# Two-layer graph network on one core: the second layer's first logits reach all partitions through DRAM instead of TensorE and ScalarE

## The chip, the core and the metric

The kernel runs on one core of a Trainium2 chip. The metric is device time in microseconds (us), from start to end of one execution; lower is better. All times of stretches and single instructions come from one profiled execution, whose span runs from the first to the last instruction.

## What is computed

The input is `x` (1250 nodes by 1024), 41250 edges and the weights of two layers. The first is a relational graph convolution over normalised rows. The second is a graph attention layer, and the change lies there. Of the reference this matters:

```python
def _L1_gnn_ref(x, W, a, src, dst):
    N = x.shape[0]
    d = W.shape[1]
    h = x @ W
    a_l, a_r = (a[0, :d], a[0, d:])
    al = h @ a_l
    ar = h @ a_r
    e = jnp.exp(-jax.nn.leaky_relu(al[src] + ar[dst], negative_slope=NEG_SLOPE))
    rowsum = jax.ops.segment_sum(e, src, num_segments=N)
    h_prime = jax.ops.segment_sum(e[:, None] * h[dst], src, num_segments=N)
    h_prime = h_prime / (rowsum[:, None] + EPS)
    return jax.nn.elu(h_prime)
...
h = jnp.maximum(_layernorm(x, axis=-1), 0.0)
x = x + _L1_gnn_ref(h, L1_gnn_W, L1_gnn_a, src, dst)
```

Every node has two logits, a first (`al`, for the node whose sum is formed) and a second (`ar`, for the neighbour). The kernel keeps no edge list for this layer: it has a matrix of edge counts, so for 125 nodes it forms the score of every pair of nodes, weighs it with the count, and multiplies the matrix of weights with `h`.

## The kernel before, in words

The 1250 nodes are ten tiles of 125 rows, nodes on partitions. All engines run instruction lists that were written out by hand; the order in the code is the order on the engine, and semaphores with absolute counts join the engines. `data(t)` is the count by which tile t is done; `pipeline(...)` runs stages over the tiles with a lag each.

The second layer has two phases. In the first (`second_layer` on each engine, from about 240 to 361 us) TensorE (`pe`) forms `h = x @ W` tile by tile: eight transposes of the normalised tile (`transposed2`, L1594), then 48 products (`products2`, L1608 to L1610; each number is split in a high and a low part, so there are three products for each). VectorE (`dve`) takes both logits of the tile from the product in PSUM (`dots`, L1159), writes them to `dot[b]` and copies them to `logits[node, 0 or 1, tile]` (L1162). ScalarE (`act`) and VectorE then write the high and low parts of `h`.

The score of a pair needs the first logits of a tile of 125 target nodes along the free dimension, the same on every partition: the tile `al_b` (125 partitions by 1250). Before, they came there so: at the end of `products2(t)` TensorE transposes a broadcast of `dot` of tile t-1 into PSUM (`broadcast`, L1618), and ScalarE copies the 125x125 result into `al_b` (`broadcast_out`, L692), where tile t holds 125 columns side by side. Tile 9's transpose and copy come later, inside the products of attention tile 0.

In the second phase (361 to 503 us), for each tile of target nodes, VectorE adds the first logits of `al_b` to the second logits (`added`, L1190, 125x1250; for tile 0 `first_scores`, L1172, in a piece of 1000 and one of 250), applies the slope (L1195), ScalarE the exponential (L696), VectorE the counts (L1199), ScalarE rounds to the high part (L701), VectorE subtracts for the low part (`low_part`, L1203, which signals `att_lo_rdy`). TensorE waits for that signal and runs 60 products for the tile (`weighted`, L1627 to L1629); one more transpose (L1622) carries the row sums, which GpSimd (`pool`) adds up. VectorE scales the result and adds the residual (`result`, L1216 to L1231). VectorE's order at the start of the phase is: scores of tile 0's last part, `added(1)`, `added(2)`, `low_part(1)`, `result(0)`, then in each step `scores(t)`, `weights(t-1)` (whose last step is the low part) and `result(t-2)`.

SyncE (`sp`) issues nearly all transfers in one list. After the last load of `x1t` it waits for the low part of `h` of tile 9 (L413), loads the residual rows `xr` of tiles 0 and 1, and then stores and loads by turns.

Of the kernel before, what the change touches and what calls it, by code (L numbers as in the profile page):

```python
# [5 lines left out]
def rgcn_gat_kernel(nc, x, src, dst, edge_type, ln_weight, w_rel, w_root, conv_bias, wo_weight, w_gat, a_gat, out):  # L6

    F32, R32, BF16, F16 = mybir.dt.float32, mybir.dt.float32r, mybir.dt.bfloat16, mybir.dt.float16
# [3 lines left out]
    N, D = x.shape  # L12
# [34 lines left out]
    FH = F // 2  # L47
    FB = F + FH + 1
    AHEAD = 4
    BAND = 112  # L50
    FP = F + 2
    CB = T + 1
# [6 lines left out]
    def data(t):  # L59
        return t + 1 + CREDIT  # L60

    def room(t):
        return t + 1
# [19 lines left out]
    def dots_done(t):  # L83
        return 2 * t + 2
# [22 lines left out]

    list_dram = nc.dram_tensor("list_scratch", [LISTED], F32, kind="Internal").ap()
    spans_dram = nc.dram_tensor("spans_scratch", [SPANS, SPAN], F32, kind="Internal").ap()
    xh_dram = nc.dram_tensor("xh_scratch", [N, D], F32, kind="Internal").ap()  # L110
    x1_dram = nc.dram_tensor("x1_scratch", [N, D], F32, kind="Internal").ap()
    row = lambda ap, t: ap[bass.ds(t * T, T), :]
# [2 lines left out]
    with ctx:  # L115
# [134 lines left out]
        def columns(adj, b, g):  # L250
# [4 lines left out]
            res_rdy zeros consts more_consts sd_rdy ssq_rdy rm_rdy hT_hi_rdy g_act win_out c_used e_rdy yT_hi_rdy  # L255
            g1_rdy gT_hi_rdy h_act att_e att_hi_rdy m_rdy asum_rdy sum_step el_rdy r_ps msgpad var_rdy rstd_rdy hT_ps wraw_hi rms_rdy
            table_rdy x_used hot_used s_ps c_ps wo_hi_rdy yT_ps rs2_rdy sd2_rdy wg_hi_rdy rstd2_rdy h_ps
            al_ps al_rdy att_v att_p p_ps rinv_rdy bn_rdy rs_rdy hT_lo_rdy g_dve win_lo deg_rdy inv_rdy
            z1_rdy zz_rdy y_rdy yT_lo_rdy bn2_rdy mv2_rdy gT_lo_rdy att_u att_lo_rdy den_rdy rr_rdy dchain
            last_in list_rdy list_out spans_out xlist_in picks_rdy rows_rdy span_rdy win_in wkeyp_rdy found_rdy total_rdy win_16 sum_16 zero_used zero_out x1_half o_half hot_ready x_ready dot_rdy  # L260
            bias_rdy ident_rdy half_hT half_hi half_lo logit_rdy first_u first_v first_e first_p first_hi first_lo sum_rdy""".split() + ["ticks"]
# [27 lines left out]
        def _(sp):  # L289
# [105 lines left out]
            for t in range(4, TILES):  # L395
                load_x1(t, t % 2)

            sp.wait_ge(S["h_dve"], data(TILES - 1))

            def out_room(t, b):  # L400
# [2 lines left out]
            def load_xr(t, b):  # L403
                sp.wait_ge(S["out_done"][b], out_room(t, b))
                move(xr[b], row(x1_dram, t), ("xr_in", b))
# [7 lines left out]
                sp.sem_inc(S["out_done"][b], 64)  # L413
            load_xr(0, 0)
            load_xr(1, 1)
            for t in range(TILES):
                store(t, t % 2)
                if t + 2 < TILES:
                    load_xr(t + 2, t % 2)
# [79 lines left out]
        def _(act):  # L499
            A = nc.scalar  # L500
            for n in ("sd_rdy", "h1_rdy", "ssq_rdy", "rm_rdy", "hT_hi_rdy", "g_act", "c_used", "e_rdy",
                      "yT_hi_rdy", "sd2_rdy", "g1_rdy", "gT_hi_rdy", "h_act", "att_e", "att_hi_rdy", "al_rdy"):
                act.sem_inc(S[n], CREDIT)
            act.sem_inc(S["el_rdy"], 2 * CREDIT)
            act.sem_inc(S["win_out"], NG)
# [177 lines left out]
            def projected(t, b, d):  # L683
                act.wait_ge(S["dot_rdy"], dots_done(t))
                A.copy(h_hi[:, bass.ds(t, 1), :].rearrange("p o (h n) -> p (o h) n", h=2),  # L685
                       ps[0:T, 4 + 2 * b:6 + 2 * b, :]).then_inc(S["h_act"], 1)
                if not (t == 0):
                    broadcast_out(t - 1, 1 - b, 2 + (1 - b))

            def broadcast_out(t, b, n):  # L690
                act.wait_ge(S["al_ps"], data(t))
                A.copy(al_b[:, bass.ds(t * T, T)], bank(n, T, T)).then_inc(S["al_rdy"], 1)  # L692

            def weighed(t, b, d):
                act.wait_ge(S["att_v"], data(t))
# [14 lines left out]
            def second_layer():  # L710
                pipeline((normed2, 0), (lambda t, b, d: transposed2(t, b, d) if t >= 2 else None, 1), (projected, 2), steps=(2, TILES))
                transposed2(TILES - 1, 1, TILES // 2 - 1)
                back_to_exp()
                act.wait_ge(S["first_v"], 1)
                A.activation(att0[:, 0:EARLY], att0[:, 0:EARLY], ACT.Exp, scale=-1.0).then_inc(S["first_e"], 1)
                projected(TILES - 2, 0, TILES // 2 - 1)
                act.wait_ge(S["first_p"], 1)
                A.copy(att0_hi[:, 0:EARLY], att0[:, 0:EARLY]).then_inc(S["first_hi"], 1)
                projected(TILES - 1, 1, TILES // 2 - 1)

                act.wait_ge(S["att_v"], data(0))
                A.activation(att0[:, EARLY:TILES], att0[:, EARLY:TILES], ACT.Exp, scale=-1.0).then_inc(S["att_e"], 1)
                act.wait_ge(S["att_p"], data(0))
                A.copy(att0_hi[:, EARLY:TILES], att0[:, EARLY:TILES]).then_inc(S["att_hi_rdy"], 1)
                weighed(1, 1, 0)
                split_att(1, 1, 0)
                broadcast_out(TILES - 1, 1, 3)
                weighed(2, 0, 1)
                normalised(0, 0, 0)
                pipeline((weighed, 0), (split_att, 1), (normalised, 2), steps=(3, TILES + 1))  # L730
# [86 lines left out]
        def _(dve):  # L817
# [334 lines left out]
            def dots(t, b):  # L1152
                dve.wait_ge(S["h_ps"], data(t))
                dve.wait_ge(S["a_in"], 32)
                halves = lambda ap: ap.rearrange("p (h n) -> p h n", h=2)
                hps = ps[0:T, 4 + 2 * b:6 + 2 * b, :]
                dve.wait_ge(S["al_ps"], room(t))
                for s in range(2):
                    V.tensor_tensor_reduce(out=halves(h_lo[:, TILES - 1, :]), in0=hps, in1=halves(a_b[:, s, :]), scale=1.0, scalar=0.0,  # L1159
                                                  op0=ALU.mult, op1=ALU.add, accum_out=dot[b][:, s:s + 1]).then_inc(S["dot_rdy"], 1)  # L1160
                    dve.wait_ge(S["dot_rdy"], 2 * t + s + 1)
                V.tensor_copy(logits[:, :, bass.ds(t, 1)], dot[b][:].unsqueeze(2)).then_inc(S["logit_rdy"], 1)  # L1162

            def projected_low(t, b):
# [3 lines left out]
                V.tensor_tensor(low, hps,  # L1168
                                h_hi[:, bass.ds(t, 1), :].bitcast(F32).rearrange("p o (h n) -> p (o h) n", h=2), ALU.subtract).then_inc(S["h_dve"], 1)

            def first_scores(lo, hi, u, n, v):
                V.tensor_tensor(att0[:, lo:hi], al_b[:, 0:T].unsqueeze(1).broadcast_to([T, hi - lo, T]),  # L1172
                                logits[:, 1, lo:hi].unsqueeze(2).broadcast_to([T, hi - lo, T]), ALU.add).then_inc(S[u], 1)
                dve.wait_ge(S[u], n)
                V.scalar_tensor_tensor(att0[:, lo:hi], att0[:, lo:hi], SLOPE, att0[:, lo:hi], ALU.mult, ALU.max).then_inc(S[v], 1)
# [9 lines left out]
            def added(t, b):  # L1185
                if t >= 3:
                    dve.wait_ge(S["att_lo_rdy"], room(t))
                    dve.wait_ge(S["asum_rdy"], room(t))
                dve.wait_ge(S["al_rdy"], data(t))
                V.tensor_tensor(att[b][:], al_b[:, bass.ds(t * T, T)].unsqueeze(1).broadcast_to([T, TILES, T]),  # L1190
                                logits[:, 1, :].unsqueeze(2).broadcast_to([T, TILES, T]), ALU.add).then_inc(S["att_u"], 1)

            def sloped(t, b):
# [38 lines left out]
            def second_layer():  # L1232
# [1 line left out]
                         steps=(2, TILES))  # L1234
                transposed2(TILES - 1, 1, TILES // 2 - 1)
                dve.wait_ge(S["gT_ps"], data(TILES - 1))
                dve.wait_ge(S["al_rdy"], data(0))
                dve.wait_ge(S["logit_rdy"], data(TILES - 3))
                first_scores(0, EARLY, "first_u", 1, "first_v")
                dots(TILES - 2, 0)  # L1240
# [103 lines left out]
        @block.tensor  # L1344
        def _(pe):
            M = nc.tensor
            for n in ("hT_ps", "g_ps", "s_ps", "yT_ps", "o_ps", "gT_ps", "h_ps", "al_ps", "r_ps"):
                pe.sem_inc(S[n], CREDIT)
            pe.sem_inc(S["p_ps"], 2 * CREDIT)
            pe.sem_inc(S["c_ps"], 3 * CREDIT)  # L1350
# [246 lines left out]
            def products2(t, b, d):  # L1597
                pe.wait_ge(S["gT_lo_rdy"], data(t))
                pe.wait_ge(S["h_dve"], room(t))
                if t < 2:  # L1600
                    pe.wait_ge(S["x1_rdy"], data(TILES - 2 + t))
                for n, k in enumerate(ORDER):
                    if t == 0:
                        pe.wait_ge(S["wg_rdy"], n + 2)
                    for h in range(2):
                        cut = slice(HALF * h, HALF * (h + 1))
                        to, hi, lo = ps[0:T, 4 + 2 * b + h, :], gT_hi[b][:, k, :], gT_lo[b][:, k, :]
                        M.matmul(to, hi, wg[k][:, 0, cut], start=n == 0, stop=False)  # L1608
                        M.matmul(to, hi, wg[k][:, 1, cut], start=False, stop=False)  # L1609
                        last = M.matmul(to, lo, wg[k][:, 0, cut], start=False, stop=n == KT - 1)  # L1610
                last.then_inc(S["h_ps"], 1)
                if t > 0:
                    broadcast(t - 1, 1 - b, 2 + (1 - b))

            def broadcast(t, b, n):
                pe.wait_ge(S["dot_rdy"], dots_done(t))
                pe.wait_ge(S["al_rdy"], room(t))
                M.transpose(bank(n, T, T), dot[b][:, 0:1].broadcast_to([T, T]), ident[0:T, 0:T]).then_inc(S["al_ps"], 1)  # L1618
            def row_sum(t, b):
                pe.wait_ge(S["asum_rdy"], data(t))  # L1620
                pe.wait_ge(S["rinv_rdy"], room(t))
# [20 lines left out]
            def second_layer():  # L1642
# [4 lines left out]
                    for h, ends in enumerate(pieces(0)):  # L1647
                        weighted(0, att0_hi, att0_lo, s, h, ends)
                pe.wait_ge(S["h_dve"], data(TILES - 1))
                broadcast(TILES - 1, 1, 3)  # L1650
                pe.wait_ge(S["att_lo_rdy"], data(0))
                for h, ends in enumerate(pieces(0)):
                    for s in range(EARLY, TILES):
# [87 lines left out]
```

## Time and profile before

| | us |
|---|---|
| three runs | 509.08, 509.80, 509.88 (median 509.80) |
| the profiled execution | 509.78 |
| its span | 508.0 |
| TensorE matmul busy | 491.1 (97%) |
| TensorE weight load busy | 422.6 (83%) |
| VectorE busy | 371.9 (73%) |
| ScalarE busy | 227.7 (45%) |
| GpSimd busy | 79.5 (16%) |
| granted TensorE clock, mean | 0.997 |

Busy time of TensorE is no peak rate, since matmuls overlap: a product of 512 columns is shown as 0.39 us long, and the next one starts 0.23 us after it. What one instruction costs the engine is read from the distance between starts, not from its duration. Of VectorE and ScalarE the durations may be added.

### The profile page before, as it was taken

The numbers are of one execution on the slowest core, as the hardware profiler recorded it, in microseconds if no ns is written. First come the engines' busy times: TensorE is split into PE (matmuls) and PEld (weight loads), VectorE is DVE, ScalarE is ACT, GpSimd is POOL, SyncE is SP. The second block draws the span as 40 slices with busy tenths as digits, with TensorE's granted clock in tenths as the row PEclk, the third lists the DMA queues.
The fourth block names the chain that finished last, engine by engine and source line by source line (L and its number), as shares of the span: only waits on it lengthen the run. The fifth ranks groups of instructions, "written<-read, shape, count | busy, mean of one in ns | idle before, by whom it ended". The sixth has DMA issues, their size and how long they took to land.

```text
span 508.0 us, 7735 instructions
## 1 busy us (share of the span) xinstructions
PE 491.1 (97%) x2953; PEld 422.6 (83%) x2953; DVE 371.9 (73%) x636; ACT 227.7 (45%) x383; POOL 79.5 (16%) x81
## 2 busy tenths in 40 slices
PE   3999999999999999999999999999999999999995
PEld 2889989989889999998788888888888878888785
DVE  4846885599899999988855555556598877877624
ACT  5865443426866666669622223333133322322211
POOL 1372313100000000002000000000073333332300
PEclk9999999999999999999999999999999999999998
DMA  9872263504013234238911111000033322222211
GB/s 263 226 244 82 81 206 119 143 10 115 2 47 115 83 116 128 83 123 310 302 43 42 41 46 53 23 1 0 1 81 89 94 82 73 69 82 81 82 43 45
DMA packets 22186, 49.15 MB, mean 97 GB/s; under 512 B 4798, under 2 KB 10709, under 8 KB 22018
## 3 DMA queue, kind: packets, MB, share of 16 engines
q1 hardware_dynamic: 20879, 44.66, 29.7%
q0 software_dynamic: 1264, 3.93, 2.2%
q8 instruction: 26, 0.43, 0.4%
q14 instruction: 17, 0.14, 0.1%
HBM read 33.05 MB, written 16.85 MB: 98 GB/s over the span
## 4 chain that ended last, share of the span: by engine, by line
PE 86%; DVE 5%; DMA 4%; ACT 3%; issue 1%; SPq 0%; DVEq 0%; ACTq 0%
PE ps L1359 11%; PE ps L1627 9%; PE ps L1629 9%; PE ps L1628 9%; PE ps L1524 9%; PE ps L1608 7%; PE ps L1609 7%; PE ps L1610 7%; PE ps L1428 4%; PE ps L1447 2%; DMA xt<-xh_scratch 2%; DMA x_scratch<-xt 1%; PE ps L1594 1%; PE ps L1580 1%; PE ps L1409 1%; PE ps L1582 1%
## 5 line engine op out<-in xcount | busy, mean ns | idle before, releaser
L1627 PE MATMUL ps<-h_hi,att_hi 125*125 125x512 f32 (+1 forms) x190 | 73.6, 387 | 0.0
L1628 PE MATMUL ps<-h_lo,att_hi 125*125 125x512 f32 (+1 forms) x190 | 72.7, 382 | 0.0
L1629 PE MATMUL ps<-h_hi,att_lo 125*125 125x512 f32 (+1 forms) x190 | 72.6, 382 | 0.0
L1608 PE MATMUL ps<-wg,gT_hi 128*125 128x512 f32 x160 | 64.0, 400 | 0.7 <-DVE wg L1115 0.7
L1609 PE MATMUL ps<-wg,gT_hi 128*125 128x512 f32 x160 | 63.1, 395 | 0.0
L1610 PE MATMUL ps<-wg,gT_lo 128*125 128x512 f32 x160 | 63.1, 394 | 0.0
L1524 PE MATMUL ps<-msg_hi,adj_hi 125*125 125x288 f32 x180 | 50.3, 304 | 0.7 <-issue 0.7
L1524 PE MATMUL ps<-msg_lo,adj_hi 125*125 125x286 f32 x180 | 45.9, 295 | 0.0
L708 ACT ACTIVATE em<-ps,rinv 125x512 f32<-125x512 f32 (+1 forms) x21 | 14.0, 669 | 63.1 <-DVE hp L1225 63.1
L1629 PEld LDWEIGHTS ps<-h_hi,att_lo 125*125 125x125 f32 x190 | 35.3, 186 | 8.0
L1627 PEld LDWEIGHTS ps<-h_hi,att_hi 125*125 125x125 f32 x190 | 35.3, 186 | 7.9
L1628 PEld LDWEIGHTS ps<-h_lo,att_hi 125*125 125x125 f32 x190 | 35.3, 186 | 7.5
L1359 PE MATMUL ps<-w_hi,hT_hi 128*125 128x430 f32 x112 | 40.7, 364 | 0.4 <-DVE hT_lo L936 0.4
L1359 PE MATMUL ps<-w_hi,hT_lo 128*125 128x430 f32 x112 | 40.2, 359 | 0.0
L1359 PE MATMUL ps<-w_lo,hT_hi 128*125 128x430 f32 x112 | 40.0, 358 | 0.0
L1159 DVE CUSTOM_DVE_ANT_0 h_lo<-ps,a_b 125x1024 fp32r<-125x1024 f32 x20 | 24.5, 1225 | 20.0 <-PE ps L1610 19.6
L1608 PEld LDWEIGHTS ps<-wg,gT_hi 128*125 128x125 f32 x160 | 29.7, 186 | 8.5 <-DVE wg L1115 1.5
L1610 PEld LDWEIGHTS ps<-wg,gT_lo 128*125 128x125 f32 x160 | 29.7, 186 | 7.2
L1609 PEld LDWEIGHTS ps<-wg,gT_hi 128*125 128x125 f32 x160 | 29.7, 186 | 6.8
L685 ACT CAST h_hi<-ps 125x1024 fp32r<-125x1024 f32 x10 | 10.1, 1014 | 54.1 <-DVE dot L1159 54.1
L1524 PEld LDWEIGHTS ps<-msg_hi,adj_hi 125*125 125x125 f32 x180 | 33.4, 186 | 1.1 <-issue 0.9
L613 ACT CAST adj_hi<-ps 125x500 fp32r<-125x500 f32 x45 | 26.7, 592 | 14.0 <-PE ps L1428 13.7
(218 smaller groups left out, 1081.7 us busy)
## 6 DMA issues: line engine op xcount, KB each, us to landing
xt<-in_x SPq DMA_DIRECT2D x10, 448.0 KB
xh_scratch<-xt SPq DMA_DIRECT2D x10, 448.0 KB
xt<-xh_scratch SPq DMA_DIRECT2D x10, 448.0 KB
x_scratch<-xt SPq DMA_DIRECT2D x10, 448.0 KB
x1t<-x_scratch SPq DMA_DIRECT2D x10, 448.0 KB
xr<-x_scratch SPq DMA_DIRECT2D x10, 448.0 KB
out_x<-xr SPq DMA_DIRECT2D x19, 224.0 KB
wg_raw<-in_L_gnn_W POOLq DMA_DIRECT2D x7, 512.0 KB, 7.7
```

The source lines that it names most:

```text
L613: A.copy(columns(adj_hi, b, g), bank_of).then_inc(S["win_out"], 1)
L708: A.activation(em[b][:, first:end], heads(b, h, (first, end)), ACT.Exp, scale=rinv[b][:, 0:1]).then_inc(S["el_rdy"], 1)
L1159: V.tensor_tensor_reduce(out=halves(h_lo[:, TILES - 1, :]), in0=hps, in1=halves(a_b[:, s, :]), scale=1.0, scalar=0.0, op0=ALU.mult, op1=AL ...
L1359: last = M.matmul(out, lhsT, rhs, start=(n == 0), stop=(n == len(terms) - 1))
L1428: last = M.matmul(win_bank(n, x), srcs, wide, start=c == 0, stop=c == SLOTS - 1)
L1524: last = M.matmul(*product, start=(s == 0 and n == 0), stop=(end and n == 1), skip_group_check=True)
L1608: M.matmul(to, hi, wg[k][:, 0, cut], start=n == 0, stop=False)
L1609: M.matmul(to, hi, wg[k][:, 1, cut], start=False, stop=False)
L1610: last = M.matmul(to, lo, wg[k][:, 0, cut], start=False, stop=n == KT - 1)
L1627: M.matmul(to, hi[:, s, :], h_hi[:, s, cut], start=s == 0, stop=False)
L1628: M.matmul(to, hi[:, s, :], h_lo[:, s, cut], start=False, stop=False)
L1629: return M.matmul(to, lo[:, s, :], h_hi[:, s, cut], start=False, stop=s == TILES - 1)
```

## The change

The ten transposes and the ten copies are gone, and with them the semaphores `al_ps` and `al_rdy`. In their place SyncE stores the first logits from `logits` to a DRAM scratch of 1250 numbers and loads them back with every partition reading the same run. This is done in two groups, tiles 0 to 6 (`AL_FIRST = 7`) and tiles 7 to 9. A partition stores its logits of the whole group in one run, so in DRAM and in `al_b` the numbers lie node by node: the logits of one tile are no longer side by side, but 7 numbers (28 bytes) apart in the first group, and 3 numbers (12 bytes) apart in the second. `al_of(t)` is the view of tile t with that step, and `first_scores` and `added` read it.

```diff
+    AL_FIRST = 7
...
+    al_dram = nc.dram_tensor("al_scratch", [N], F32, kind="Internal").ap()
...
+            def store_al(first, end):
+                sp.wait_ge(S["logit_rdy"], data(end - 1))
+                sp.dma_start(al_dram[first * T:end * T].rearrange("(n t) -> n t", n=T), logits[:, 0, first:end]).then_inc(S["al_out"], 16)
+
+            def load_al(n, first, end):
+                sp.wait_ge(S["al_out"], 16 * n)
+                sp.dma_start(al_b[:, first * T:end * T],
+                             al_dram[first * T:end * T].partition_broadcast(T)).then_inc(S["al_in"], 16)
+            store_al(0, AL_FIRST)
+            load_al(1, 0, AL_FIRST)
+            store_al(AL_FIRST, TILES)
             sp.wait_ge(S["h_dve"], data(TILES - 1))
...
             load_xr(0, 0)
             load_xr(1, 1)
+            load_al(2, AL_FIRST, TILES)
...
-                if not (t == 0):
-                    broadcast_out(t - 1, 1 - b, 2 + (1 - b))
-
-            def broadcast_out(t, b, n):
-                act.wait_ge(S["al_ps"], data(t))
-                A.copy(al_b[:, bass.ds(t * T, T)], bank(n, T, T)).then_inc(S["al_rdy"], 1)
...
-                broadcast_out(TILES - 1, 1, 3)
...
-                dve.wait_ge(S["al_ps"], room(t))
...
+            def al_of(t):
+                first, end = (0, AL_FIRST) if t < AL_FIRST else (AL_FIRST, TILES)
+                return al_b[:, first * T:end * T].rearrange("p (n t) -> p t n", t=end - first)[:, t - first]
+
             def first_scores(lo, hi, u, n, v):
-                V.tensor_tensor(att0[:, lo:hi], al_b[:, 0:T].unsqueeze(1).broadcast_to([T, hi - lo, T]),
+                V.tensor_tensor(att0[:, lo:hi], al_of(0).unsqueeze(1).broadcast_to([T, hi - lo, T]),
                                 logits[:, 1, lo:hi].unsqueeze(2).broadcast_to([T, hi - lo, T]), ALU.add).then_inc(S[u], 1)
...
-                dve.wait_ge(S["al_rdy"], data(t))
-                V.tensor_tensor(att[b][:], al_b[:, bass.ds(t * T, T)].unsqueeze(1).broadcast_to([T, TILES, T]),
+                dve.wait_ge(S["al_in"], 16 if t < AL_FIRST else 32)
+                V.tensor_tensor(att[b][:], al_of(t).unsqueeze(1).broadcast_to([T, TILES, T]),
                                 logits[:, 1, :].unsqueeze(2).broadcast_to([T, TILES, T]), ALU.add).then_inc(S["att_u"], 1)
...
-                dve.wait_ge(S["al_rdy"], data(0))
+                dve.wait_ge(S["al_in"], 16)
...
-                if t > 0:
-                    broadcast(t - 1, 1 - b, 2 + (1 - b))
-
-            def broadcast(t, b, n):
-                pe.wait_ge(S["dot_rdy"], dots_done(t))
-                pe.wait_ge(S["al_rdy"], room(t))
-                M.transpose(bank(n, T, T), dot[b][:, 0:1].broadcast_to([T, T]), ident[0:T, 0:T]).then_inc(S["al_ps"], 1)
...
-                broadcast(TILES - 1, 1, 3)
```

On SyncE's queue, before, between the last load of `x1t` (rows to be normalised) and the first store of the output; `xr` are the residual rows, `x_scratch` the rows in DRAM, and the names behind `waits` are semaphores:

```order
L292 DMA x1t<-x_scratch 112x1024 [waits x1_out1,gT_ps]
L292 DMA x1t<-x_scratch 13x1024
L292 DMA xr<-x_scratch 112x1024 [waits h_dve,out_done0]
L292 DMA xr<-x_scratch 13x1024
L292 DMA xr<-x_scratch 112x1024 [waits out_done1]
L292 DMA xr<-x_scratch 13x1024
L292 DMA out_x<-xr 112x512 [waits res_rdy]
```

The same place after (its line numbers are those of the changed kernel):

```order
L294 DMA x1t<-x_scratch 112x1024 [waits x1_out1,gT_ps]
L294 DMA x1t<-x_scratch 13x1024
L402 DMA al_scratch<-logits 125x7 [waits logit_rdy]
L406 DMA al_b<-al_scratch 125x875 [waits al_out]
L402 DMA al_scratch<-logits 125x3 [waits logit_rdy]
L294 DMA xr<-x_scratch 112x1024 [waits h_dve,out_done0]
L294 DMA xr<-x_scratch 13x1024
L294 DMA xr<-x_scratch 112x1024 [waits out_done1]
L294 DMA xr<-x_scratch 13x1024
L406 DMA al_b<-al_scratch 125x375 [waits al_out]
L294 DMA out_x<-xr 112x512 [waits res_rdy]
```

Three transfers stand ahead of the loads of `xr` now, and one behind them, ahead of the first store of the output.

On TensorE, before, at the end of the last tile's `x @ W` (weights `wg`, high and low part `gT_hi` and `gT_lo` of the normalised rows) and the start of the attention products:

```order
L1609 MATMUL ps<-wg,gT_hi 125x512
L1610 MATMUL ps<-wg,gT_lo 125x512
L1618 MATMUL ps<-ident,dot 125x125 [waits al_rdy,dot_rdy]
L1627 MATMUL ps<-h_hi,first_att_hi 125x512 [waits first_lo,h_dve]
L1628 MATMUL ps<-h_lo,first_att_hi 125x512
L1629 MATMUL ps<-h_hi,first_att_lo 125x512
```

And after:

```order
L1619 MATMUL ps<-wg,gT_hi 125x512
L1620 MATMUL ps<-wg,gT_lo 125x512
L1630 MATMUL ps<-h_hi,first_att_hi 125x512 [waits first_lo,h_dve]
L1631 MATMUL ps<-h_lo,first_att_hi 125x512
L1632 MATMUL ps<-h_hi,first_att_lo 125x512
```

One transpose less stands between the two blocks; the same holds at nine other places. VectorE runs the same instructions in the same order as before.

## Rows read from the trace of the kernel before

**Rows 1.** The page: busy share of TensorE, and the chain that ended last.

```profile
PE 491.1 (97%) x2953; PEld 422.6 (83%) x2953; DVE 371.9 (73%) x636; ACT 227.7 (45%) x383; POOL 79.5 (16%) x81
PE 86%; DVE 5%; DMA 4%; ACT 3%; issue 1%; SPq 0%; DVEq 0%; ACTq 0%
```

**Rows 2.** Busy time by engine in two stretches of the second layer (start:end, length, engines).

```profile
255.00:360.00 105.00, 105.00 (x490) 85.55 (x489) 60.30 (x109) 32.28 (x51) 0.00 (x0) 1.00 0.11 30
360.00:480.00 120.00, 120.00 (x524) 96.19 (x523) 95.24 (x118) 35.66 (x39) 40.68 (x38) 1.00 0.25 73
```

**Rows 3.** All transposes of L1618: durations, first and last start.

```profile
L1618 PE MATMUL ps<-ident,dot x10: 270/272/272, 265.8 to 372.8; 125*125 125x125 f32 x10
```

**Rows 4.** Timeline of TensorE, without and with L1618 (start us, us, engine, line).

```profile
240.59 1.02 PE L1594 MATMUL ps<-ident,x1t 125*128 125x125 f32 x8
...
241.68 0.40 PE L1609 MATMUL ps<-wg,gT_hi 128*125 128x512 f32 x1
...
265.81 0.27 PE L1618 MATMUL ps<-ident,dot 125*125 125x125 f32 x1
265.92 1.02 PE L1594 MATMUL ps<-ident,x1t 125*128 125x125 f32 x8
...
267.01 0.39 PE L1609 MATMUL ps<-wg,gT_hi 128*125 128x512 f32 x1
```

**Rows 5.** ScalarE's copies into al_b, all of them.

```profile
L692 ACT COPY al_b<-ps 125x125 f32<-125x125 f32 x10 | 2.7, 267 | 0.1
```

**Rows 6.** Timeline of SyncE's queue: a store to DRAM, and the load that waits for it.

```profile
147.82 0.76 SPq L292 DMA_DIRECT2D x_scratch<-xt  x2
151.00 0.75 SPq L292 DMA_DIRECT2D xt<-xh_scratch  x2
```

**Rows 7.** Line L475: seven loads of 512 KB, time from issue to landing.

```profile
DMA to landing us min/median/max: 5.4/7.7/12.1
```

**Rows 8.** Timeline of VectorE: tile 6's logits, tile 0's first scores, tile 8's logits.

```profile
328.98 0.17 DVE L1162 COPY logits<-dot 125x2 f32<-125x2 f32 x1
...
344.38 1.19 DVE L1172 TENSOR_TENSOR first_att<-al_b,logits 125x1000 f32<-125x1000 f32 x1
...
350.61 1.22 DVE L1159 CUSTOM_DVE_ANT_0 h_lo<-ps,a_b 125x1024 fp32r<-125x1024 f32 x1 [3.80 <-PE ps L1610]
```

**Rows 9.** ScalarE by line and shape: writes side by side, and writes 1152 bytes apart (L562).

```profile
L718 ACT CAST first_att_hi<-first_att 125x1000 fp32r<-125x1000 f32 x1 | 1.0, 1030 | 0.1
...
L724 ACT CAST first_att_hi<-first_att 125x250 fp32r<-125x250 f32 x1 | 0.4, 403 | 1.3 <-DVE first_att L1179 1.3
...
L562 ACT CAST msg_hi<-ones 125x20 fp32r<-125x20 f32 x1 | 0.2, 228 | 0.0
```

**Rows 10.** Timeline of VectorE from the last tile's logits to tile 2's low part.

```profile
361.79 1.22 DVE L1159 CUSTOM_DVE_ANT_0 h_lo<-ps,a_b 125x1024 fp32r<-125x1024 f32 x1 [5.08 <-PE ps L1610]
...
365.32 1.45 DVE L1190 TENSOR_TENSOR att<-al_b,logits 125x1250 f32<-125x1250 f32 x1
...
371.66 1.66 DVE L1190 TENSOR_TENSOR att<-al_b,logits 125x1250 f32<-125x1250 f32 x1
373.24 1.71 DVE L1203 TENSOR_TENSOR att_lo<-att,att_hi 125x1250 fp32r<-125x1250 f32 x1
...
382.45 1.45 DVE L1190 TENSOR_TENSOR att<-al_b,logits 125x1250 f32<-125x1250 f32 x1
...
388.08 1.46 DVE L1203 TENSOR_TENSOR att_lo<-att,att_hi 125x1250 fp32r<-125x1250 f32 x1 [1.31 <-ACT att_hi L701]
```

**Rows 11.** Timeline of TensorE: the first attention product of tile 1 and of tile 2.

```profile
375.77 0.47 PE L1627 MATMUL ps<-h_hi,att_hi 125*125 125x512 f32 x1
...
389.85 0.40 PE L1627 MATMUL ps<-h_hi,att_hi 125*125 125x512 f32 x1
```

**Rows 12.** Timeline of VectorE and TensorE: tile 3's low part and first product.

```profile
400.20 1.46 DVE L1203 TENSOR_TENSOR att_lo<-att,att_hi 125x1250 fp32r<-125x1250 f32 x1 [1.31 <-ACT att_hi L701]
...
403.87 0.40 PE L1627 MATMUL ps<-h_hi,att_hi 125*125 125x512 f32 x1
```

More of the change, by code:

```diff
@@ L257, in rgcn_gat_kernel @@
             table_rdy x_used hot_used s_ps c_ps wo_hi_rdy yT_ps rs2_rdy sd2_rdy wg_hi_rdy rstd2_rdy h_ps
-            al_ps al_rdy att_v att_p p_ps rinv_rdy bn_rdy rs_rdy hT_lo_rdy g_dve win_lo deg_rdy inv_rdy
+            al_out al_in att_v att_p p_ps rinv_rdy bn_rdy rs_rdy hT_lo_rdy g_dve win_lo deg_rdy inv_rdy
             z1_rdy zz_rdy y_rdy yT_lo_rdy bn2_rdy mv2_rdy gT_lo_rdy att_u att_lo_rdy den_rdy rr_rdy dchain
@@ L501, in _ @@
             for n in ("sd_rdy", "h1_rdy", "ssq_rdy", "rm_rdy", "hT_hi_rdy", "g_act", "c_used", "e_rdy",
-                      "yT_hi_rdy", "sd2_rdy", "g1_rdy", "gT_hi_rdy", "h_act", "att_e", "att_hi_rdy", "al_rdy"):
+                      "yT_hi_rdy", "sd2_rdy", "g1_rdy", "gT_hi_rdy", "h_act", "att_e", "att_hi_rdy"):
                 act.sem_inc(S[n], CREDIT)
@@ L1346, in _ @@
             M = nc.tensor
-            for n in ("hT_ps", "g_ps", "s_ps", "yT_ps", "o_ps", "gT_ps", "h_ps", "al_ps", "r_ps"):
+            for n in ("hT_ps", "g_ps", "s_ps", "yT_ps", "o_ps", "gT_ps", "h_ps", "r_ps"):
                 pe.sem_inc(S[n], CREDIT)
```

## The prediction

> **What bounds the kernel now.** I read the busy shares and the chain of waits first: TensorE is busy 97% of the span, and 86% of the chain that ended last lies on it [rows 1]. The busy time by stretches then shows that this holds without a gap in both phases of the second layer: TensorE is busy in all 105 us from 255 to 360 and in all 120 us from 360 to 480 [rows 2]. So whatever leaves TensorE's list in this layer is gained, and ScalarE's work (32 of 105 us, 36 of 120 us) is worth nothing by itself. VectorE has air on average (60 of 105, 95 of 120 us). The average hides one place, which the timelines show: after the last tile's `x @ W`, VectorE runs with hardly a pause from 361.79 us to 388 us, except for 1.31 us in which it waits for ScalarE [rows 10], and what it makes there is what TensorE takes next. Tile 1's low part ends at 373.24 + 1.71 = 374.95 us [rows 10], and TensorE's first product with it starts at 375.77 [rows 11]: 0.82 us to spare. Tile 2's ends at 388.08 + 1.46 = 389.54, and TensorE starts on it at 389.85: 0.31 us to spare. Tile 3's ends at 401.66, needed at 403.87 [rows 12]: 2.2 us, and it grows from there. The change touches TensorE's list on one side, and on the other an operand of the additions that stand in this stretch of VectorE.
>
> **TensorE loses ten transposes.** The trace gives 0.27 us for one [rows 3], but matmuls overlap, so I compare distances. From the start of a block of eight transposes to the second product behind it is 241.68 - 240.59 = 1.09 us without L1618 and 267.01 - 265.92 = 1.09 us with it; L1618 itself stands 0.11 us ahead of its block [rows 4]. So each costs 0.11 us of TensorE, ten cost 1.1 us. Eight stand before the last tile's product ends, and bring that end, and all that VectorE starts from it, 0.88 us forward. The other two stand between that end and the first product of tile 1, and only bring forward by 0.22 us the moment at which TensorE asks for VectorE's results: the spare at tile 2 is then 0.31 - 0.22 = 0.09 us.
>
> **ScalarE loses ten copies** of 0.27 us, 2.7 us in all [rows 5]. None is waited for in the stretch above, so I cost this at nothing.
>
> **SyncE gets four transfers.** The first store waits for tile 6's logits, which VectorE has at 328.98 + 0.17 = 329.15 us [rows 8]; SyncE has nothing queued until the loads of `xr` behind the last tile. The trace has no store of 28 bytes from each partition. The nearest row is a store of a whole tile, from whose issue to the issue of the load that waits for it 3.2 us pass [rows 6]. The load of 437 KB I take at the 7.7 us of loads of 512 KB, at most their 12.1 us [rows 7]. `al_b` is then there at 329.15 + 3.2 + 7.7 = 340.1 us, at the latest at 344.5. VectorE first asks for it at 344.38, and is idle for 3.80 us before the next logits at 350.61 [rows 8], so this is hidden. What queues behind VectorE's wait is its whole list, first ScalarE's exponential for tile 0; that cover is used up if the load lands some 4 us past 344.4. The second store ends its wait with tile 9's logits, ahead of the signal for which the loads of `xr` wait anyway. The second load stands behind them, is asked for only by tile 7's scores, more than 40 us later, and delays no store of the output, since none is ready yet. All this costs nothing.
>
> **VectorE reads the logits with a step.** Its instructions are the same in number, order and size. But the first logits of tiles 0 to 6 now lie 28 bytes apart. No row of VectorE shows such an operand, so I bound it. From below: nothing, if every element still takes its 1.04 ns (1250 elements of L1190 take 1.45 us [rows 10], 1000 of L1172 take 1.19 us [rows 8], so 0.26 us for 250). From above: VectorE's own time per element doubles, 1.04 ns more. The nearest row is one of ScalarE, a write of 20 numbers that lie 1152 bytes apart [rows 9]. ScalarE's writes of numbers side by side take (1030 - 403) / 750 = 0.836 ns per element and 194 ns fixed; 20 elements would take 211 ns, and this one takes 228, so 17 / 20 = 0.85 ns more per element, twice the time. It is another engine, a write and a short one, so its fixed part could be off by as much; still it is the only row with numbers far apart, and I take its 0.85 ns.
>
> The Trainium skill has two statements on this, which speak against each other. "Advanced Engine Details and Errata", section SBUF Cachelines, says that an engine needs at least two accesses in the same 16 bytes to run at full rate and pays a penalty where each access meets another line; 28 bytes would pay, 12 bytes hardly. "VectorE: DVE Perf Modes", section Mode 1× (REGULAR), says that this mode makes no assumptions and copes with odd strides, one result a cycle. ScalarE's row agrees with the first; no row here shows VectorE's case.
>
> The cost at p ns per element: up to tile 2's low part, VectorE runs the last 250 elements of tile 0's scores and `added` for tiles 1, 2 and 3 [rows 10], 4000 elements in all. The 1000-element piece at 344.38 becomes 0.85 us longer, inside the idle 3.80 us. With p = 0.85, the shift is 0.21 us from the 250 elements and 1.06 us from each `added`. Tile 1's low part comes 2.33 us later, against 0.82 - 0.22 = 0.60 us to spare: TensorE waits 1.7 us. Tile 2's comes 3.40 us later, at 392.94 instead of 389.54 (ScalarE's part between, the 1.31 us, moves along, since it starts from VectorE's results), so TensorE starts on it 3.09 us later than 389.85 in the same frame. Tile 3's comes 4.46 us later, at 406.12, while TensorE now asks at 403.87 + 3.09 = 406.96; from here on VectorE's round is the shorter one and nothing more is lost. What is lost is not given back, since TensorE has no gap from there to the end.
>
> **The sum.** The profiled execution took 509.78 us, within 0.02 us of the median of 509.80, so one stands for the other. Change: -0.88 us for the eight transposes, +3.09 us for the later start of tile 2: +2.2 us, 512.0 us. In general the change is -1.1 us up to p = 0.02 ns, and above that 4.0 p - 0.31 - 0.88 = 4.0 p - 1.19 us, which is zero at p = 0.30 ns.
>
> **The rivals.** *Read at full rate* (p below 0.02 ns). Only the transposes count: -1.1 us, 508.7 us, and tile 2's 0.09 us just hold. For it: nothing in the number of elements changes, and VectorE's rate could be set by the engine and not by the memory. Against it: ScalarE's row. This is the side faster; it decides below 0.02 ns per element. It is what the Trainium skill's page "VectorE: DVE Perf Modes" gives. *Doubling by VectorE's own cycle* (p = 1.04): 1.30 us for each `added`, 4.16 us at tile 2, 3.90 - 0.88 = +3.0 us, 512.8 us. For it: ScalarE's row is a doubling too, of its own time per element. *A small penalty* (p from 0.02 to 0.55): between -1.0 and +1.0 us, 508.8 to 510.8 us; the gain on TensorE is eaten at tile 2, as the eight transposes' time comes back as a wait. *The load lands late*: past 344.38 + 3.80 = 348.2 us each us of delay is one of the end; the load alone would have to take 15.8 us, against 12.1 of the slowest in [rows 7]. A landing 3 us later than that would give 509.78 - 1.1 + 3 = 511.7 us.
>
> **How the numbers follow.** A measurement of this kernel can tell about 0.2% (1.0 us) from no change. Chances: the forecast, a penalty of 0.55 to 0.95 ns, 0.36; full rate 0.33; the doubling, 0.95 to 1.2 ns, 0.15; small penalty 0.10; late load or more than a doubling 0.06. Full rate lies at the border of 0.2%: of its 0.33 I give 0.20 to faster and 0.13 to the same. So faster 0.20, same 0.13 + 0.10 = 0.23, slower 0.57. Cases of both signs hold most of the chance. The likeliest one's own range is 510.8 to 512.4 us; the range for 8 in 10 reaches from most of the full-rate case, 508.6, to just above the doubling, 513.2.
>
> **What would show it.** Right: `added` of tiles 1 to 6 takes some 2.5 us instead of 1.45, those of tiles 7 to 9 (step of 12 bytes) about as long as before; TensorE waits for VectorE's low part before tile 1 and tile 2, by some 1.7 and 1.6 us; no L1618; the first load lands before 344 us. Wrong: `added` at 1.45 us, TensorE without a gap, and the end 1.1 us earlier. Were VectorE to wait for `al_in`, the costing of the transfers would be what failed.

## The result and the profile after

The changed kernel takes 511.74 us (median of 10 runs), the kernel before 509.27 us (10 runs beside them). The ratio is 1.0046 with a 95% interval of 1.0034 to 1.0057: 0.46% slower, some 2.3 us. The profiled execution of after took 511.54 us, its span is 509.6 us, its granted clock 0.997 as before.

The page of after: TensorE's share and the chain that ended last, against [rows 1].

```profile
PE 490.2 (96%) x2943; PEld 420.2 (82%) x2943; DVE 381.0 (75%) x636; ACT 226.2 (44%) x373; POOL 80.6 (16%) x81
PE 80%; DVE 10%; ACT 4%; DMA 4%; issue 1%; SPq 0%; DVEq 0%; ACTq 0%
```

TensorE has ten instructions less and VectorE the same number, yet VectorE is busy 9.1 us longer, and its share of the chain doubled from 5 to 10%. The stretches of [rows 2], after, show where TensorE lost its unbroken row:

```profile
255.00:360.00 105.00, 105.00 (x485) 84.97 (x485) 60.88 (x107) 30.98 (x43) 0.00 (x0) 1.00 0.12 34
360.00:480.00 120.00, 117.24 (x508) 92.96 (x507) 102.40 (x117) 34.06 (x36) 39.84 (x36) 1.00 0.25 74
```

Nothing is lost up to 360 us. In the 120 us behind it, TensorE is idle for 2.8 us and VectorE busy for 7.2 us more. What TensorE waited for there is in its timeline of after, at tile 1 and tile 2 (in brackets the idle time and what ended it):

```profile
374.02 0.40 PE L1632 MATMUL ps<-h_hi,first_att_lo 125*125 125x512 f32 x1
374.83 0.37 PE L1625 MATMUL ps<-ident,asum 125*125 125x125 f32 x1 [0.42 <-POOL asum L509]
376.15 0.50 PE L1630 MATMUL ps<-h_hi,att_hi 125*125 125x512 f32 x1 [0.94 <-DVE att_lo L1213]
...
390.10 0.39 PE L1632 MATMUL ps<-h_hi,att_lo 125*125 125x512 f32 x1
391.89 0.50 PE L1630 MATMUL ps<-h_hi,att_hi 125*125 125x512 f32 x1 [1.40 <-DVE att_lo L1213]
```

These are the waits for tile 1's and tile 2's low parts, where there had been 0.82 and 0.31 us to spare [rows 10, 11], and ahead of them a short one for the row sums that GpSimd adds up. The idle times in brackets add up to 2.76 us, but more is lost, since a product that has to wait no longer overlaps the one ahead of it. In the kernel before, the last product of tile 0 and the row-sum transpose are:

```profile
375.51 0.40 PE L1629 MATMUL ps<-h_hi,first_att_lo 125*125 125x512 f32 x1
375.74 0.27 PE L1622 MATMUL ps<-ident,asum 125*125 125x125 f32 x1
```

There tile 1's first product starts at 375.77 [rows 11], 0.26 us after tile 0's last one; after, it starts 2.13 us behind it, 1.87 us later. Tile 2's first product starts 1.79 us behind the one ahead of it instead of 0.23, 1.56 us later. By the distance between starts the two places cost 3.43 us.

Why VectorE is late stands in its own timeline of after, next to [rows 8] and [rows 10]; L1182 is `first_scores`, L1200 `added`, L1213 the low part:

```profile
343.34 2.15 DVE L1182 TENSOR_TENSOR first_att<-al_b,logits 125x1000 f32<-125x1000 f32 x1
...
363.25 0.65 DVE L1182 TENSOR_TENSOR first_att<-al_b,logits 125x250 f32<-125x250 f32 x1
...
364.27 2.62 DVE L1200 TENSOR_TENSOR att<-al_b,logits 125x1250 f32<-125x1250 f32 x1
...
371.77 2.74 DVE L1200 TENSOR_TENSOR att<-al_b,logits 125x1250 f32<-125x1250 f32 x1
374.42 1.68 DVE L1213 TENSOR_TENSOR att_lo<-att,att_hi 125x1250 fp32r<-125x1250 f32 x1
...
383.60 2.59 DVE L1200 TENSOR_TENSOR att<-al_b,logits 125x1250 f32<-125x1250 f32 x1
...
390.37 1.46 DVE L1213 TENSOR_TENSOR att_lo<-att,att_hi 125x1250 fp32r<-125x1250 f32 x1 [1.31 <-ACT att_hi L709]
...
423.40 2.60 DVE L1200 TENSOR_TENSOR att<-al_b,logits 125x1250 f32<-125x1250 f32 x1
...
436.68 1.84 DVE L1200 TENSOR_TENSOR att<-al_b,logits 125x1250 f32<-125x1250 f32 x1
```

Every instruction that reads the logits 28 bytes apart takes longer: 2.60 us where [rows 10] have 1.45, 2.15 where [rows 8] have 1.19. The low part beside them, which reads numbers side by side, takes the 1.46 us it took before. From tile 7 on, at 12 bytes, it is 1.84 us.

The transfers are not waited for. SyncE's queue after, with the first store, the load that waits for it, the second store and the second load:

```profile
328.26 0.26 SPq L402 DMA_DIRECT2D al_scratch<-logits  x1
329.70 0.25 SPq L406 DMA_DIRECT2D al_b<-al_scratch  x1
363.24 0.25 SPq L402 DMA_DIRECT2D al_scratch<-logits  x1
369.90 1.57 SPq L294 DMA_DIRECT2D xr<-x_scratch  x4
371.52 0.29 SPq L406 DMA_DIRECT2D al_b<-al_scratch  x1
```

The load was issued 1.4 us after the store, and its traffic is over by 335 us, more than 8 us ahead of the first use at 343.34.

A single execution starts the second layer some tenths of a us earlier or later than another, and the runs of before scatter by more than the effect. So the traces are best compared over two inner stretches: from tile 0's to tile 9's logits on VectorE (nine tiles of `x @ W`), and from there to the last tile's row-sum transpose on TensorE. The three marks of before:

```profile
256.50 0.17 DVE L1162 COPY logits<-dot 125x2 f32<-125x2 f32 x1
...
364.32 0.17 DVE L1162 COPY logits<-dot 125x2 f32<-125x2 f32 x1
...
495.08 0.27 PE L1622 MATMUL ps<-ident,asum 125*125 125x125 f32 x1
```

And of after:

```profile
256.13 0.17 DVE L1168 COPY logits<-dot 125x2 f32<-125x2 f32 x1
...
363.05 0.17 DVE L1168 COPY logits<-dot 125x2 f32<-125x2 f32 x1
...
497.22 0.27 PE L1625 MATMUL ps<-ident,asum 125*125 125x125 f32 x1
```

The first stretch went from 107.82 to 106.92 us, 0.90 less; the second from 130.76 to 134.17, 3.41 more. Together 2.51 us, against the measured 2.3 us (1.7 to 2.9 by the interval).

### The profile page after: what moved, and what is told of

Read it like the earlier page. It is cut to its first block, busy times and chain, and to the rows that moved or that the text cites. A ratio compares the mean times of both kernels' runs of the same rounds, so it can differ in the third digit from the quotient of the medians.

```text
span 509.6 us, 7698 instructions
## 1 busy us (share of the span) xinstructions
PE 490.2 (96%) x2943; PEld 420.2 (82%) x2943; DVE 381.0 (75%) x636; ACT 226.2 (44%) x373; POOL 80.6 (16%) x81
## 4 chain that ended last, share of the span: by engine, by line
PE 80%; DVE 10%; ACT 4%; DMA 4%; issue 1%; SPq 0%; DVEq 0%; ACTq 0%
PE ps L1369 11%; PE ps L1534 9%; PE ps L1630 7%; PE ps L1632 7%; PE ps L1631 7%; PE ps L1618 7%; PE ps L1619 7%; PE ps L1620 7%; PE ps L1438 4%; PE ps L1457 2%; DVE att L1200 2%; DMA xt<-xh_scratch 1%; DMA x_scratch<-xt 1%; PE ps L1604 1%; PE ps L1590 1%
## 5 line engine op out<-in xcount | busy, mean ns | idle before, releaser
L1618 PE MATMUL ps<-wg,gT_hi 128*125 128x512 f32 x160 | 63.7, 398 | 0.7 <-DVE wg L1122 0.7
L1618 PEld LDWEIGHTS ps<-wg,gT_hi 128*125 128x125 f32 x160 | 29.7, 185 | 8.2 <-DVE wg L1122 1.1
```

## The experiments

Two theories stood against each other first: that the step between the logits slows VectorE, or that the way through DRAM does (traffic beside VectorE's reads, or a load that lands in the stretch). Two kernels make one half of the change each, with the changed kernel as the whole.

**The step alone.** The kernel before, with another place for each number in `al_b`:

```diff
+    def al_of(al_b, t):
+        first, end = next(g for g in GROUPS if g[0] <= t < g[1])
+        return al_b[:, first * T:end * T].rearrange("p (n t) -> p t n", t=end - first)[:, t - first]
...
-                A.copy(al_b[:, bass.ds(t * T, T)], bank(n, T, T)).then_inc(S["al_rdy"], 1)
+                A.copy(al_of(al_b, t), bank(n, T, T)).then_inc(S["al_rdy"], 1)
```

`GROUPS` is `((0, 7), (7, 10))`, and `first_scores` and `added` read `al_of(al_b, t)`.

> The kernel before, in which TensorE and ScalarE still bring the first logits to al_b; only the place changes: ScalarE writes them node by node, 28 bytes apart for tiles 0 to 6 and 12 bytes apart for 7 to 9, and VectorE reads them so. If the step is what costs, added takes 2.6 us for tiles 1 to 6 and 1.84 us for 7 to 9 as in the changed kernel, tile 2's low part comes 0.23 + 3 x 1.14 = 3.65 us later against 0.31 us to spare, and the kernel is 3.3 us slower than before (0.66%). If the transfers through DRAM are what slows VectorE, added stays at 1.45 us and the time at that of before.

Ratio 1.0060 (1.0039 to 1.0081), some 3.1 us slower. VectorE's timeline of this kernel (L1195 is `added`, L1208 the low part):

```profile
365.87 2.58 DVE L1195 TENSOR_TENSOR att<-al_b,logits 125x1250 f32<-125x1250 f32 x1
373.33 2.75 DVE L1195 TENSOR_TENSOR att<-al_b,logits 125x1250 f32<-125x1250 f32 x1
...
385.15 2.60 DVE L1195 TENSOR_TENSOR att<-al_b,logits 125x1250 f32<-125x1250 f32 x1
...
391.93 1.46 DVE L1208 TENSOR_TENSOR att_lo<-att,att_hi 125x1250 fp32r<-125x1250 f32 x1 [1.31 <-ACT att_hi L706]
```

The same durations as in the changed kernel, without any transfer. Its first stretch is that of before (107.79 us), its second 134.15 us, as after.

**The transfers alone.** The changed kernel with the numbers stored tile by tile, so that the load lays them side by side:

```diff
-                sp.dma_start(al_dram[first * T:end * T].rearrange("(n t) -> n t", n=T), logits[:, 0, first:end]).then_inc(S["al_out"], 16)
+                sp.dma_start(al_dram[first * T:end * T].rearrange("(t n) -> n t", n=T), logits[:, 0, first:end], allow_slow_non_contiguous=True).then_inc(S["al_out"], 16)
...
-                return al_b[:, first * T:end * T].rearrange("p (n t) -> p t n", t=end - first)[:, t - first]
+                return al_b[:, t * T:(t + 1) * T]
```

> The changed kernel, but the store writes the logits tile by tile into DRAM, as single numbers of 4 bytes (875 and 375 of them), so that the load lays them side by side in al_b. If the step is what costs, added is back at 1.45 us, TensorE has no gap, and only the ten transposes count: 1.1 us faster than before (0.2%). If the transfers are what slows VectorE, added stays near 2.6 us and the time 2.3 us above before. A third way: 875 single numbers take so long to store that VectorE waits for the load past 344 us; each us past 348 us would then be one of the end.

Ratio 0.9985 (0.9973 to 0.9998), some 0.8 us faster than before, and the fastest of the kernels tried. All its `added` (durations are minimum, median, maximum in ns) and SyncE's queue:

```profile
L1200 DVE TENSOR_TENSOR att<-al_b,logits x9: 1452/1454/1661, 365.1 to 462.1; 125x1250 f32<-125x1250 f32 x9
```

```profile
329.32 0.27 SPq L402 DMA_DIRECT2D al_scratch<-logits  x1
335.87 0.25 SPq L406 DMA_DIRECT2D al_b<-al_scratch  x1
```

`added` is back at 1.45 us, and TensorE has no wait in the second layer. The two stretches are 106.92 and 130.61 us, 0.90 and 0.15 less than before: together 1.05 us, where ten transposes were costed at 1.1. The store of 875 single numbers takes longer, 6.6 us until the load is issued instead of 1.4, and the load's traffic ends about 342 us; VectorE asks at 344.41. So the third way did not come about, but only some 2 us are left until VectorE would wait, and behind them its idle 3.80 us [rows 8].

These two settle the first question: the step costs, and the transfers cost nothing.

**Where VectorE's time counts.** The layout of the first experiment with `GROUPS` as `((0, 1), (1, 2), (2, 3), (3, 4), (4, 10))`:

> The kernel before with the logits of tiles 0 to 3 side by side and those of tiles 4 to 9 node by node, 24 bytes apart. If only the stretch up to tile 2 has no time to spare, added takes some 2.6 us for six tiles (6.8 us more of VectorE in all) and the time stays that of before, within 0.2%. If VectorE's time counts wherever it stands, the kernel is several us slower, up to 6.8 us.

Ratio 1.0015 (1.0003 to 1.0027). `added` of this kernel, two of its nine:

```profile
382.83 1.45 DVE L1195 TENSOR_TENSOR att<-al_b,logits 125x1250 f32<-125x1250 f32 x1
394.95 2.51 DVE L1195 TENSOR_TENSOR att<-al_b,logits 125x1250 f32<-125x1250 f32 x1
```

Six of them take some 2.5 us, 6.3 us more of VectorE in all. Between the marks TensorE has no wait, and the stretches are 107.82 and 130.76 us, both equal to before to the last digit. The 6.8 us of the rival are excluded. The ratio's 0.15% is 0.8 us, with an interval that just leaves out no change; the trace has none of it in these two stretches, so it lies outside them or in the scatter of the runs, and this stays open.

**The split of the groups.** The changed kernel with one number changed:

```diff
-    AL_FIRST = 7
+    AL_FIRST = 3
```

> The changed kernel with 3 tiles in the first group instead of 7: tiles 0 to 2 lie 12 bytes apart, tiles 3 to 9 28 bytes. If the time goes by the step and by the stretch up to tile 2: added takes 1.84 us for tiles 1 and 2 and 2.6 us from tile 3 on, tile 2's low part comes 0.08 + 2 x 0.385 + 1.14 = 1.99 us later, 0.09 us is to spare, and the transposes give 1.1 us: 0.8 us slower than before (0.16%), between the kernel before and the changed one. If it is the number of tiles read with 28 bytes that counts (seven in each), it is as slow as the changed kernel, 2.3 us above before.

Ratio 1.0026 (1.0013 to 1.0040), some 1.3 us slower. Its `added` for tiles 1, 2 and 3, and the only wait of TensorE that the profile lists between the marks:

```profile
364.81 1.85 DVE L1200 TENSOR_TENSOR att<-al_b,logits 125x1250 f32<-125x1250 f32 x1
371.56 2.04 DVE L1200 TENSOR_TENSOR att<-al_b,logits 125x1250 f32<-125x1250 f32 x1
382.71 2.62 DVE L1200 TENSOR_TENSOR att<-al_b,logits 125x1250 f32<-125x1250 f32 x1
```

```profile
PE ps L1630 <- DVE att_lo L1213: 1.4, 1, 1.4
```

This wait is tile 2's. Tile 1 has a shorter one that does not show as idle time:

```profile
374.95 0.27 PE L1625 MATMUL ps<-ident,asum 125*125 125x125 f32 x1
375.26 0.50 PE L1630 MATMUL ps<-h_hi,att_hi 125*125 125x512 f32 x1
```

Its first product starts 0.31 us after the transpose, where the kernel before has 0.03, so 0.28 us later; 0.85 us of delay less the prediction's 0.60 us to spare give 0.25.

The stretches are 106.92 and 132.60 us: 0.90 less and 1.84 more, 0.94 us together where 0.8 was worked out. Seven tiles are read with 28 bytes in this kernel as in the changed one, so it is not their number that counts but where they stand.

**How the price goes with the step.** Two layouts on the kernel before, `GROUPS` as `((0, 2), (2, 5), (5, 10))` and `((0, 4), (4, 10))`:

> The kernel before with the first logits laid out in groups of 2, 3 and 5 tiles: 8 bytes apart for tiles 0 and 1, 12 for 2 to 4, 20 for 5 to 9. Theory of lines of 16 bytes (full rate where two numbers or more are read from a line, the full penalty where each read meets a new one): added takes 1.45 us at 8 bytes, 1.84 at 12 and 2.6 at 20, and the kernel is 0.77 - 0.31 = 0.5 us slower than before. Theory of a penalty that grows evenly with the step (0.038 ns for each byte beyond 4): 1.65, 1.84 and 2.2 us, and 0.7 us slower.

> The kernel before with the first logits in groups of 4 and 6 tiles: 16 bytes apart for tiles 0 to 3, 24 for 4 to 9. Theory of lines of 16 bytes: added takes 2.6 us at 16 and at 24 bytes, tile 2's low part comes 3.65 us later and the kernel is 3.3 us slower than before. Theory of a penalty that grows evenly with the step: 2.0 us at 16 and 2.4 at 24 bytes, and 4000 x 0.46 ns - 0.31 us = 1.5 us slower.

Steps of 8, 12 and 20 bytes (tiles 1, 3 and 5; tile 2 is left out, since GpSimd works beside it), and of 16 and 24 bytes (tiles 1 and 5) in the other kernel:

```profile
365.51 1.45 DVE L1195 TENSOR_TENSOR att<-al_b,logits 125x1250 f32<-125x1250 f32 x1
...
383.00 1.82 DVE L1195 TENSOR_TENSOR att<-al_b,logits 125x1250 f32<-125x1250 f32 x1
...
407.99 2.52 DVE L1195 TENSOR_TENSOR att<-al_b,logits 125x1250 f32<-125x1250 f32 x1
```

```profile
365.50 2.37 DVE L1195 TENSOR_TENSOR att<-al_b,logits 125x1250 f32<-125x1250 f32 x1
...
410.67 2.52 DVE L1195 TENSOR_TENSOR att<-al_b,logits 125x1250 f32<-125x1250 f32 x1
```

| step, bytes | 4 | 8 | 12 | 16 | 20 | 24 | 28 |
|---|---|---|---|---|---|---|---|
| `added`, us | 1.45 to 1.46 | 1.45 | 1.82 to 1.85 | 2.37 to 2.39 | 2.52 to 2.58 | 2.49 to 2.52 | 2.55 to 2.63 |
| more per element, ns | 0 | 0 | 0.3 | 0.74 | 0.86 | 0.84 | 0.92 |

The durations leave out `added` of tile 2; all the others of each step, in all kernels, lie in these ranges.

The ratios are 1.0009 (0.9994 to 1.0024; 0.5 us, where 0.5 and 0.7 were expected, so the time does not decide) and 1.0066 (1.0045 to 1.0088, from four runs; 3.4 us, 3.3 expected against 1.5). That the second comes so near to 3.3 is luck: at 16 bytes `added` takes 2.37 us and not 2.6, and the two stretches of that trace, 107.81 and 133.50 us, are only 2.7 us more than before. The even growth falls: at 8 bytes nothing is paid, where it gave 1.65 us, and at 16 bytes most of the price is there at once. Lines of 16 bytes fit at 8 bytes and from 16 on, though not exactly: the price still rises from 0.74 ns at 16 bytes to 0.92 at 28. At 12 bytes two of every four numbers are alone in their line, which would cost half of that, 0.37 to 0.46 ns; 0.3 are measured. The 1.84 us expected there were read from the changed kernel, so they test nothing.

## Why the prediction was right

**TensorE's gain** was a term of 0.88 us for eight transposes; the first stretch shortened by 0.90 us in each of the three kernels without them (106.92 us in after and in the second and fourth experiment). The remaining two give 0.15 us in the second experiment, where TensorE does not wait. Where it waits they give nothing: the second stretch is the same with them (134.15 us in the first experiment) and without (134.17 us in after).

**VectorE's price per element** was taken as 0.85 ns from ScalarE's short write [rows 9]; it is 0.92 ns at 28 bytes, 0.94 for the 250-element piece (0.65 us) and 0.96 for the 1000-element one (2.15 us). So the row led to the right size, 8% too low at the bulk, though it is another engine and a write. This is partly luck: ScalarE itself pays some 1.1 ns for a number written 28 bytes apart (last section), and the row rested on 17 ns. No row of before that the prediction had shows VectorE reading with a step, and reading at full rate had a chance of 0.33 beside the 0.36 of the forecast. The bound from above, 1.04 ns, was not reached, and the bound from below is excluded. (In the sum for the doubling, 4.16 us less 0.31 is 3.85 us and not 3.90; its +3.0 us stands.)

**The place** held: 4000 elements up to tile 2's low part, and nothing from tile 3 on, as the third experiment shows by itself. With the measured price, 0.23 us for the small piece and 1.17, 1.08 and 1.14 us for three `added` make 3.62 us, less 0.31 us to spare: 3.31 us against 3.41 in the second stretch. With 0.90 us of gain that gives 2.4 us; 2.2 us were forecast and 2.3 measured. Part of why the forecast lies so near the median is luck, since single runs scatter over 2 us.

**The transfers** were costed at nothing, and nothing waited for them. Both were costed too long: 1.4 us instead of 3.2 passed from the store's issue to the load's, and some 5.3 us instead of 7.7 until the load's traffic was over.

Two steps were wrong, both too small to move the sum. First, tiles 7 to 9 were said to take about as long as before, "12 bytes hardly" paying; they take 1.84 us instead of 1.45. This is hidden there, but the fourth experiment shows it in the time when it stands ahead. Second, the waits were put down to VectorE's low part alone. Their sizes came out, 1.87 and 1.56 us by the distance between starts where 1.7 and 1.6 were forecast. But 0.42 of the 1.36 us in which TensorE is idle at tile 1 went to GpSimd's row sums of tile 0, which the prediction did not look at. GpSimd's last addition for them, before and after:

```profile
372.08 1.55 POOL L495 TENSOR_TENSOR asum<-some 125x125 f32<-125x125 f32 x1
...
372.19 2.59 POOL L509 TENSOR_TENSOR asum<-some 125x125 f32<-125x125 f32 x1
```

It started while VectorE ran `added` of tile 2 and ended 0.3 us after it, in both traces and in those of all six experiments, so it lasted as long as that `added` made it. Before, its end at 373.63 us was 2.1 us ahead of the transpose that takes it. After, it did not change the time, because tile 1's low part came later still.

The Trainium skill's "Advanced Engine Details and Errata", section SBUF Cachelines, wants at least two accesses to the same 16 bytes for full rate and has a penalty where each access meets another line. The runs agree in kind: nothing is paid at 8 bytes, where two numbers share 16 bytes, and 0.74 to 0.92 ns per number at 16 to 28 bytes.

The Trainium skill's "VectorE: DVE Perf Modes", section Mode 1× (REGULAR), has odd steps work in this mode at one result a cycle. Here they work, but 1250 elements take 2.60 us at 28 bytes where they take 1.45 side by side.

## What to carry to other kernels

A transfer or a transpose that is cheap where it is taken out is paid where its product is read: ask for each operand of the changed layout how far apart its numbers lie, and who reads it how often. Here 125 numbers are read ten times over, so it is better to let one hidden store scatter single numbers (6.6 us that nobody waits for) and keep the reads side by side; that kernel is 0.8 us faster than before, and the changed one 2.3 us slower. And an engine that is busy 80% of the time on average can still have 0.3 us to spare at one place: a change of some tenths of a us on a side engine is judged there, at the first tiles of a phase, not by the average.

## What was not expected of the hardware

The step between 4-byte numbers at which VectorE starts to pay lies between 8 and 12 bytes, and the full price is nearly reached at 16. ScalarE's writes pay as well: in the first experiment its copy of 125 numbers into `al_b` takes 406 ns at the median where [rows 5] have 267, about 1.1 ns more per number. In the two kernels of the last experiment these copies take 0.28 us at 8 bytes, 0.33 to 0.34 at 12, 0.38 to 0.40 at 16 and 0.39 to 0.41 at 20 and 24, so ScalarE's writes start to pay at the same step as VectorE's reads.

The load of `al_b` keeps only a third of the DMA engines' time busy. In the stretch from 332 to 334 us of after no other transfer is under way, and the busy share of the 16 engines is 0.31 and 0.33 (next to last column; the last is GB/s); behind 335 us nothing moves:

```profile
332.00:333.00 1.00, 1.00 (x6) 0.83 (x5) 0.33 (x2) 0.57 (x2) 0.00 (x0) 1.00 0.31 108
333.00:334.00 1.00, 1.00 (x6) 0.79 (x5) 0.00 (x0) 1.00 (x2) 0.00 (x0) 1.00 0.33 133
...
335.00:336.00 1.00, 1.00 (x6) 0.81 (x5) 1.00 (x2) 0.00 (x0) 0.00 (x0) 1.00 0.00 0
```

0.31 would be 5 of the 16 engines without a pause, or all 16 for a third of the time; these rows do not tell which. The transfer has 125 rows, in one piece; the kernel's other loads of 125 rows are cut into 112 and 13. Whether the row count causes it was not tried here.
